# A two-block transformer kernel: the loads of stacked q and k parts issued by SP instead of ACT, with wider stores and more buffers

## The chip, the cores and the metric

The kernel runs on one core of one Trainium2 chip. The metric is the device time of one execution in microseconds (us); the time before is the median of three runs.

## The reference

Eight sequences of 512 tokens with 512 features (float32) go through two transformer blocks, each modulated by a condition vector. The first block has one attention head over all 512 features and an MLP with a GELU after both layers. The second has 16 heads of 32 features with a rotary embedding on q and k, an output projection and an ordinary MLP. Cut to the part that the change touches, the attention of the second block:

```python
xn = layer_norm(x, norm1_g, norm1_b) * (1 + scale_msa) + shift_msa
q, k, v = [(xn @ W).reshape(B, N, 16, 32).transpose(0, 2, 1, 3) for W in (Wq, Wk, Wv)]
q = q * cos + rotate_half(q) * sin
k = k * cos + rotate_half(k) * sin
attn = softmax(einsum('bhnd,bhmd->bhnm', q, k) * 32 ** -0.5)
out = einsum('bhnm,bhmd->bhnd', attn, v).transpose(0, 2, 1, 3).reshape(B, N, C) @ Wo
x = x + gate_msa * out
```

## The kernel before

There are four stages: `PA` (attention of the first block), `PB` (its MLP), `PC` (attention of the second block, written as the function `heads` of each engine) and `PD` (its MLP). Precision is kept by splitting every operand into a high and a low part and adding three products (`product`, L1207 to L1209). Each engine has its own program; semaphores join them, and on each engine instructions run in the order in which they are written. That holds for the transfers too: SP and ACT each issue theirs between their other steps, so a transfer's wait holds up all that stands behind it on that engine.

The change touches `heads` alone. There a counter `at` runs over *halves*: head `E` of 128 (8 sequences with 16 heads) has the halves `2E` and `2E+1`, a sequence has 32. A group `G` is four heads, 8 halves. In each half TensorE (PE) does, for different heads: two score products (`scores`, L1440), two transposed score products with the row of maxima folded in (`scores_t`, L1453), four products with v (`attend`, L1467 and L1468), and half of a projection unit (`unit_half`, L1207 to L1209, six matmuls). `UNIT_START` says in which half a unit (q, k, v or output piece) begins.

The steps around the change:

- **Stacks.** After a q or k unit, DVE applies the rotary factors (L861, L863, L878), ACT and DVE make the high and low part in `NAT` (L1087, L882), and ACT stores both to DRAM (`store_parts`, L1137, 512 KB). One half later at the earliest ACT loads them back as stacked operands `QT`, `KT` of 96 rows (`load_stacks`, L1147, three loads of 256 KB). It first waits at L1146 for the store to land (`c_nst`). `STACK_LOADS` sets the halves of the loads, counted from the sequence's first half.
- **Maxima.** DVE takes each row's maximum (L889), transposes them (L895), and SP moves them as four small rows into `QT` (L463); `scores_t` waits for that.
- **Head output.** ACT copies the product with v out of its PSUM bank (`copy_out`, L1095) into `SLD`, one buffer; DVE adds the parts (L903), which frees the bank for the next head; SP moves the row of denominators to `DEN` (L470). The next `copy_out` waits for this transfer.
- **Normalising a group.** DVE inverts the denominators (L910), SP stores them to DRAM (L475), waits for that in the next half, and loads them back into `RC`, each row repeated over 32 partitions (L493, one transfer); DVE multiplies (`normalise`, L915). SP's other transfers stand behind its wait, DVE's other steps behind L915.

Other names of the rows below: L300 loads the next q or k weights on ACT, L571 and L866 to L872 are steps of POOL and DVE without which the next unit can't start, and L362, L450 and L454 are SP's loads of gates and residual tiles and its stores of tiles.

Of the kernel before, what the change touches and what calls it, by code (L numbers as in the profile page):

```python
# [18 lines left out]
F32 = mybir.dt.float32  # L19
# [6 lines left out]
P = 128  # L26
# [40 lines left out]
            UNIT_START[HALVES * (_n + 1) + 9 + 2 * _t] = ("o", _n, _t)  # L67
UNIT_TURN = {UNIT_START[_at]: _i for _i, _at in enumerate(sorted(UNIT_START))}
N_UNITS = len(UNIT_TURN)
STACK_LOADS = [(0, 0, -9), (1, 0, -7), (0, 1, 0), (1, 1, 0), (0, 2, 7), (1, 2, 9), (0, 3, 16), (1, 3, 16)]  # L70
FIRST_HALF, LAST_HALF = -15, NP + 11


# [31 lines left out]
def build(nc, a):  # L105
    ctx = ExitStack()
    with ctx:
# [70 lines left out]
        XR = [f(4096 + 512 * i, 512) for i in range(TT)]  # L178
        OA = [f(5120, 512), f(5632, 512)]
        TMP_C = f(6144, 512)  # L180
        SLD = F[0:2 * HD + 1, 6656:7168]
        RT = [f(7680, 512), f(8192, 512)]
        RS_C, PERM = f(8704, 512), f(9216, P)
        RC = f(9728, 512)
        PE = [f(10240, 2, 512), f(11264, 2, 512)]

# [28 lines left out]
        MN = [nc.alloc_sbuf_tensor_at(f"minus_max_{i}", [P, 32], F32R, offset=mod_at + 128 * i) for i in range(2)]  # L215
        MT = [nc.alloc_sbuf_tensor_at(f"minus_max_T_{i}", [P, 32], F32, offset=mod_at + 256 + 128 * i) for i in range(2)]

        PS = ctx.enter_context(nc.psum_tensor("psum", [P, 8, 512], F32))
        VECQ, VECK, VECB1 = 80, 84, 88

# [1 line left out]
        x_mid = [nc.dram_tensor(f"x_after_{c}", (B, S, D), F32, kind="Internal").ap() for c in "abc"]  # L222
        gates_d = nc.dram_tensor("gates", (4, B, D), F32, kind="Internal").ap()
        inv_rows = nc.dram_tensor("inverse_rows", (2, HG, S), F32, kind="Internal").ap()
        stack_d = nc.dram_tensor("stack_parts", (2, 2, HD, HG, 2, S), F32, kind="Internal").ap()
        wqk_d = nc.dram_tensor("qk_weights_split", (P, 2, 2 * KC, B, 64), F32, kind="Internal").ap()
        x_in = [a["x"], *x_mid]
        x_out = [*x_mid, a["out"]]
# [78 lines left out]
        def _(sp):  # L307
# [128 lines left out]

            def heads():

                def load_tile(n, t):

                    if t < 2 and n == 0:
                        sp.wait_ge(stored, 16 * stored_turn(PC, 0))
                    elif t < 2:
                        sp.wait_ge(c_xst[t], 32 * n)
                    elif n < B - 1:
                        sp.wait_ge(c_xst[t % 2], 32 * n + 16)
                    else:
                        sp.wait_ge(c_ol, KC * B)
                    i = t if n == B - 1 else t % 2
                    sp.dma_start(XR[i], x_in[PC][n, P * t:P * t + P, :]).then_inc(c_xr[i], 16)  # L450

                def store_tile(n, t):
                    sp.wait_ge(res_done, TT * seq(PC, n) + t + 1)
                    sp.dma_start(x_out[PC][n, P * t:P * t + P, :], XR[t if n == B - 1 else t % 2]).then_inc(c_xst[t % 2], 16)  # L454

                for at in range(FIRST_HALF, LAST_HALF):
                    n, j = at // HALVES, at % HALVES
                    if at % 2 == 0:
                        E = at // 2 + 1
                        if 0 <= E < NH:  # L460
                            sp.wait_ge(c_mt, E + 1)
                            for s in range(TT):
                                sp.dma_start(QT[E % 8][96:97, P * s:P * s + P].bitcast(F32), MT[E % 2][s::32]).then_inc(c_row[E % 2], 16)  # L463
                        E = at // 2 - 2
                        if 0 <= E < NH:
                            G, q = E // HG, E % HG
                            if q == 0:
                                since(sp, c_deni, G - 1)
                            sp.wait_ge(c_ocp, E + 1)
                            sp.dma_start(DEN[:, G % 2, q], SLD[2 * HD:2 * HD + 1, :]).then_inc(c_den[q], 16)  # L470
                        E = at // 2 - 3
                        if 0 <= E < NH and E % HG == HG - 1:
                            G = E // HG
                            sp.wait_ge(c_deni, G + 1)
                            sp.dma_start(inv_rows[G % 2].rearrange("q (p i) -> p q i", i=S // P), DENI[:, G % 2]).then_inc(c_denst, 16)  # L475
                        if at == -10:
                            sp.wait_ge(c_tab_t, 2)
                            load_ln(PC, 1)
                        if j == 2 and 1 <= n <= B:
                            sp.wait_ge(res_done, TT * seq(PC, n - 1))  # L480
                            load_gate(PC, n - 1)
                        if at == NP - 14:
                            for s_ in c_nst:
                                sp.wait_ge(s_, 16 * KC * B)
                        if at >= NP - 14 and at < NP - 6:
                            load_unit(W_FIRST[PD] + (at - NP + 14) // 2)
                    else:
                        E = (at - 7) // 2
                        if 0 <= E < NH and E % HG == HG - 1:
                            G = E // HG  # L490
                            sp.wait_ge(c_denst, 16 * (G + 1))
                            since(sp, c_on, G)
                            sp.dma_start(RC, inv_rows[G % 2].unsqueeze(1).broadcast_to([HG, HD, S])).then_inc(c_rcld, 16)  # L493
                        if 1 <= n < B:
                            if j == 5:
                                load_tile(n - 1, 0)
                                load_tile(n - 1, 1)
                            if j in (13, 15, 17, 19):
                                store_tile(n - 1, (j - 13) // 2)
# [89 lines left out]
        def _(dve):  # L589
# [245 lines left out]
            def heads():  # L835
# [12 lines left out]
                    dve.memset(MN[i][:].bitcast(F32), 0.0).then_inc(c_ones, 1)  # L848

                for b in range(2):  # L850
                    cols = [x.rearrange("p (h r) -> p h r", r=HD) for x in (PERM, ID_F[:])]
                    dve.tensor_copy(cols[0][:, :, HD // 2 * b:HD // 2 * (b + 1)], cols[1][:, :, 1 - b::2]).then_inc(c_ones, 1)

                def evacuate(unit):
# [42 lines left out]
                def sum_head(E):  # L897

                    G, q = E // HG, E % HG
                    if q == 0:  # L900
                        since(dve, c_ol, G - 1)
                    dve.wait_ge(c_ocp, E + 1)
                    dve.tensor_tensor(OA[G % 2][HD * q:HD * (q + 1)], PS[HD:2 * HD, 6, :], SLD[0:HD], ALU.add).then_inc(c_oadd, 1)  # L903

                def invert(G):

# [3 lines left out]
                    dve.reciprocal(DENI[:, G % 2], DEN[:, G % 2]).then_inc(c_deni, 1)  # L910

                def normalise(G):
                    dve.wait_ge(c_rcld, 16 * (G + 1))
                    dve.wait_ge(c_oadd, HG * (G + 1))
                    dve.tensor_tensor(OA[G % 2], OA[G % 2], RC, ALU.mult).then_inc(c_on, 1)  # L915

# [69 lines left out]
        def _(act):  # L986
# [83 lines left out]
            def heads():  # L1070
# [18 lines left out]
                def copy_out(E):  # L1089

                    act.wait_ge(c_att, 2 * E + 2)
                    since(act, c_oadd, E - 1)
                    if E >= 1:
                        act.wait_ge(c_den[(E - 1) % HG], 16 * ((E - 1) // HG + 1))
                    act.activation(SLD, PS[0:2 * HD + 1, 6, :], ACT.Identity).then_inc(c_ocp, 1)  # L1095

                def exponential(at):

# [34 lines left out]
                def store_parts(w, G):  # L1133

                    act.wait_ge(c_ql, 2 * G + w + 1)
                    since(act, c_stk[w][G % 2], 48 * (G // 2))
                    act.dma_start(stack_d[w, G % 2].rearrange("i q a f -> q i (a f)"), NAT[:, 2 * w:2 * w + 2, :].bitcast(F32)).then_inc(c_nst[w], 16)  # L1137

                def load_stacks(w, G):

                    act.wait_ge(c_nst[w], 16 * (G + 1))
                    since(act, c_st, 8 * G - 8)
                    base = 18944 + 4096 * (G % 2)
                    for copy in range(3):
                        part = (0, 0, 1)[copy] if w == 0 else (0, 1, 0)[copy]
                        dst = R[HD * copy:HD * copy + HD, base:base + 4096].rearrange("i (q w f) -> i q w f", q=HG, w=2)[:, :, w]  # L1146
                        act.dma_start(dst.bitcast(F32), stack_d[w, G % 2, :, :, part]).then_inc(c_stk[w][G % 2], 16)  # L1147

                for at in range(FIRST_HALF, LAST_HALF):
                    n, j = at // HALVES, at % HALVES  # L1150
# [24 lines left out]
                    unit = UNIT_START.get(at - 5)  # L1175
                    if unit and unit[0] in "qk":
                        store_parts("qk".index(unit[0]), KC * unit[1] + unit[2])
                    for w, g, when in STACK_LOADS:
                        m, k = (at - when) // HALVES, (at - when) % HALVES
                        if k == 0 and 0 <= m < B:  # L1180
                            load_stacks(w, KC * m + g)
                    unit = UNIT_START.get(at - 2)
                    if unit and unit[0] in "qk":
                        u = rotary(*unit)
# [18 lines left out]
        def _(pe):  # L1203
# [190 lines left out]
            def heads():  # L1394
# [76 lines left out]
                def permute(u, at):  # L1471

                    pe.wait_ge(c_uev, units_done("qk"[u % 2], u // 2 // KC, u // 2 % KC))
                    since(pe, c_max, min(at + 4, 2 * NH))
                    pe.matmul(PS[:, 0, :], PERM, RS_C, start=True, stop=True).then_inc(c_perm, 1)

                def transpose_next(n, ks):

# [92 lines left out]
```

## Time and profile before

| | |
|---|---|
| median of 3 runs | 3440.54 us (3434.31 to 3447.2) |
| the profiled execution | 3467.06 us |
| its span, first to last instruction | 3465.2 us |
| PE busy | 3047.3 us (88%) |
| DVE, ACT, POOL busy | 42%, 36%, 26% |
| mean granted TensorE clock | 0.95 |
| stage `PC` | about 1350 to 2730 us |

The profile is of one execution. A wait's row gives the instruction that waited, what released it, the sum, how often and the longest. In the chain of waits each piece is the one that the end hung on at that time. A transfer's "us to landing" runs from its issue to its last byte. The granted clock is 1.00 at 2.4 GHz and 0.50 at 1.2 GHz.

### The profile page before, as it was taken

What the parts mean: (1) busy time and instruction counts of PE and PEld (TensorE: products, weight loads), DVE (VectorE), ACT (ScalarE), POOL (GpSimd) and SP (SyncE); (2) the same over time, 40 slices, a digit from 0 to 9 for tenths busy, and PEclk for the clock granted to TensorE, in tenths of its full rate; (3) what the DMA queues carried; (4) which work ended last, traced back from release to release, by engine and by line L of the source; (5) the groups of instructions that cost most, each with busy time, mean ns of one, the idle gap of its engine ahead of it and who ended that gap; (6) DMA issues with size and microseconds to landing.
All of it is one profiled execution on the core that took longest, in us unless ns stands there. A gap on an engine that the chain in (4) does not pass through costs nothing.

```text
span 3465.2 us, 35824 instructions
## 1 busy us (share of the span) xinstructions
PE 3047.3 (88%) x12629; PEld 2302.8 (66%) x12629; DVE 1446.5 (42%) x2217; ACT 1247.8 (36%) x1767; POOL 903.3 (26%) x487
## 2 busy tenths in 40 slices
PE   7999999999999996777777777777776899999998
PEld 4788866888888884455555554554454588888887
DVE  4344444422222224555555565555566342222221
ACT  1232322333333232544444445454445322222221
POOL 0010100111110012545454545454545200000000
PEclk9999999999999998889989899998988899999999
DMA  4321222211111124434344444444443321110000
GB/s 174 116 79 39 70 97 98 94 34 34 40 44 48 49 87 117 106 99 124 104 120 104 121 106 123 108 125 107 108 107 92 101 79 40 39 39 32 27 33 28
DMA packets 261236, 285.08 MB, mean 82 GB/s; under 512 B 74256, under 2 KB 156408, under 8 KB 261128
## 3 DMA queue, kind: packets, MB, share of 16 engines
q1 hardware_dynamic: 156856, 159.97, 14.6%
q10 hardware_dynamic: 104272, 123.75, 13.4%
q8 instruction: 59, 0.97, 0.1%
q14 instruction: 49, 0.40, 0.0%
HBM read 211.51 MB, written 71.63 MB: 82 GB/s over the span
## 4 chain that ended last, share of the span: by engine, by line
PE 63%; DMA 17%; DVE 6%; SPq 5%; issue 3%; ACT 3%; POOL 2%; ACTq 2%; DVEq 0%; POOLq 0%
PE psum L1207 19%; PE psum L1209 18%; PE psum L1208 18%; DMA work<-inverse_rows 5%; DMA inverse_rows<-denominators_inv 4%; SPq L463 4%; DMA stack_parts<-rotary_T 3%; PE psum L1230 2%; DVE minus_max L889 2%; PE psum L1440 2%; DMA denominators<-work 2%; DMA pe_operands<-minus_max_T 1%; ACTq L1147 1%; PE psum L1467 1%; PE psum L1453 1%
## 5 line engine op out<-in xcount | busy, mean ns | idle before, releaser
L1207 PE MATMUL psum<-pe_operands 128*128 128x512 f32 x3200 | 1287.1, 402 | 189.0 <-DVE pe_operands L866 60.2
L1209 PE MATMUL psum<-pe_operands 128*128 128x512 f32 x3200 | 1268.5, 396 | 0.0
L1208 PE MATMUL psum<-pe_operands 128*128 128x512 f32 x3200 | 1268.1, 396 | 0.0
L1207 PEld LDWEIGHTS psum<-pe_operands 128*128 128x128 f32 x3200 | 613.2, 192 | 367.8 <-DVE pe_operands L866 72.4
L559 POOL TENSOR_TENSOR pe_operands<-work,pe_operands 128x1024 fp32r<-128x1024 f32 x256 | 615.4, 2404 | 695.0 <-ACT pe_operands L1108 693.6
L1209 PEld LDWEIGHTS psum<-pe_operands 128*128 128x128 f32 x3200 | 613.3, 192 | 133.0
L1208 PEld LDWEIGHTS psum<-pe_operands 128*128 128x128 f32 x3200 | 614.3, 192 | 125.1
L804 DVE TENSOR_TENSOR pe_operands<-work,pe_operands 128x512 fp32r<-128x512 f32 x256 | 187.8, 734 | 996.1 <-ACT pe_operands L1060 996.1
L889 DVE TENSOR_REDUCE minus_max<-psum 128x2 fp32r<-128x1024 f32 x256 | 312.5, 1221 | 211.0 <-PE psum L1440 210.5
L1103 ACT ACTIVATE work<-psum 128x1024 f32<-128x1024 f32 x256 | 262.0, 1023 | 282.7 <-PE psum L1453 253.4
L544 POOL TENSOR_TENSOR work<-work 128x512 f32<-128x512 f32 x96 | 127.8, 1351 | 698.6 <-DVE work L833 403.5
L1467 PE MATMUL psum<-pe_operands 128*68 128x512 f32 x512 | 233.3, 456 | 69.2 <-DVE work L903 69.1
L1108 ACT ACTIVATE pe_operands<-psum 128x1024 fp32r<-128x1024 f32 x256 | 260.9, 1019 | 0.0
L1453 PE MATMUL psum<-pe_operands 97*128 97x512 f32 x512 | 183.7, 443 | 84.0 <-DMA pe_operands<-minus_max_T 84.0
L1057 ACT ACTIVATE work<-psum 128x512 f32<-128x512 f32 x128 | 76.6, 598 | 472.7 <-PE psum L1209 472.7
L1057 ACT ACTIVATE work<-psum,vectors_T 128x512 f32<-128x512 f32 x128 | 88.1, 689 | 428.0 <-PE psum L1209 428.0
L530 POOL TENSOR_TENSOR rstd<-var_eps,minus_half 128x4 f32<-128x4 f32 x32 | 33.4, 1043 | 763.4 <-DVE var_eps L689 762.6
L1468 PE MATMUL psum<-pe_operands 128*68 128x512 f32 x512 | 216.9, 424 | 0.0
L1440 PE MATMUL psum<-pe_operands 96*128 96x512 f32 x512 | 185.2, 446 | 26.7 <-ACT work L1124 12.6
L1453 PEld LDWEIGHTS psum<-pe_operands 97*128 97x128 f32 x512 | 106.6, 215 | 124.1 <-DMA pe_operands<-minus_max_T 100.6
L1095 ACT ACTIVATE work<-psum 65x512 f32<-65x512 f32 x128 | 75.8, 592 | 297.9 <-issue 126.7
L1467 PEld LDWEIGHTS psum<-pe_operands 128*68 128x68 f32 x512 | 77.1, 151 | 155.2 <-DVE work L903 119.3
(103 smaller groups left out, 2204.3 us busy)
## 6 DMA issues: line engine op xcount, KB each, us to landing
pe_operands<-stack_parts ACTq DMA_DIRECT2D x192, 256.0 KB, 4.6
stack_parts<-rotary_T ACTq DMA_DIRECT2D x64, 512.0 KB
pe_operands<-qk_weights_split ACTq DMA_DIRECT2D x62, 512.0 KB, 5.2
work<-in_x SPq DMA_DIRECT2D x16, 1024.0 KB, 6.4
work<-x_after_a SPq DMA_DIRECT2D x16, 1024.0 KB, 7.0
weight_stage<-in_W SPq DMA_DIRECT2D x64, 256.0 KB, 3.0
work<-x_after_c SPq DMA_DIRECT2D x15, 1024.0 KB, 5.9
conditioning_weights<-in_Wc SPq DMA_DIRECT2D x6, 2048.0 KB, 11.7
```

Of the source, the lines that this page charges most:

```text
L559: pool.tensor_tensor(PTL[at % 3], PE[at % 2], PTH[at % 3].bitcast(F32), ALU.subtract).then_inc(c_pl, 1)
L804: dve.tensor_tensor(HL[j % 4], HID[j % 4], HH[j % 4].bitcast(F32), ALU.subtract).then_inc(m_lo[phase], 1)
L889: dve.tensor_reduce(MN[E % 2][:, 2 * i:2 * i + 2], PS[:, 0:2, :], AX.X, ALU.max, negate=True).then_inc(c_max, 1)
L1103: act.activation(PE[at % 2], PS[:, 2 + 2 * (at % 2):4 + 2 * (at % 2), :], ACT.Exp, scale=SCALE1).then_inc(c_exp, 1)
L1108: act.activation(PTH[at % 3], PS[:, 2 + 2 * (at % 2):4 + 2 * (at % 2), :], ACT.Exp, scale=SCALE1).then_inc(c_hi, 1)
L1207: pe.matmul(out, xh, wh, start=start, stop=False)
L1208: pe.matmul(out, xh, wl, start=False, stop=False)
L1209: return pe.matmul(out, xl, wh, start=False, stop=stop)
L1440: mm = pe.matmul(PS[:, x, :], QT[E % 8][0:96, P * s:P * s + P], KT[E % 8][0:96], start=True, stop=True)
L1453: mm = pe.matmul(PS[:, 2 + 2 * (at % 2) + x, :], KT[E % 8][0:97, P * t:P * t + P], QT[E % 8][0:97], start=True, stop=True)
L1467: pe.matmul(PS[0:VW, 6, :], v, PTH[at % 3][:, x], start=i + x == 0, stop=False)
L1468: mm = pe.matmul(PS[0:VW, 6, :], v, PTL[at % 3][:, x], start=False, stop=i + x == 2)
```

## The change

The loads of the stacks move from ACT's program to SP's, behind the rows of maxima and ahead of the denominators, in even halves: four of eight loads one half later. The scratch tensor `stack_parts` has head before feature, so that the store is one transfer over 128 rows on both sides. `SLD` has two buffers, so `copy_out` of head E waits for the denominators of head E-2. The load of `RC` is four transfers of 32 rows. `PERM` moves to make room.

```diff
-STACK_LOADS = [(0, 0, -9), (1, 0, -7), (0, 1, 0), (1, 1, 0), (0, 2, 7), (1, 2, 9), (0, 3, 16), (1, 3, 16)]
+STACK_LOADS = [(0, 0, -8), (1, 0, -6), (0, 1, 0), (1, 1, 0), (0, 2, 8), (1, 2, 10), (0, 3, 16), (1, 3, 16)]
...
-        SLD = F[0:2 * HD + 1, 6656:7168]
+        SLD = [F[0:2 * HD + 1, at:at + 512] for at in (6656, 9216)]
...
-        stack_d = nc.dram_tensor("stack_parts", (2, 2, HD, HG, 2, S), F32, kind="Internal").ap()
+        stack_d = nc.dram_tensor("stack_parts", (2, 2, HG, HD, 2, S), F32, kind="Internal").ap()
...
+                def load_stacks(w, G):
+
+                    sp.wait_ge(c_nst[w], 16 * (G + 1))
+                    since(sp, c_st, 8 * G - 8)
...
+                        sp.dma_start(dst.bitcast(F32), stack_d[w, G % 2, :, :, part].rearrange("q i f -> i q f")).then_inc(c_stk[w][G % 2], 16)
...
+                        for w, g, when in STACK_LOADS:
+                            m, k = (at - when) // HALVES, (at - when) % HALVES
+                            if k == 0 and 0 <= m < B:
+                                load_stacks(w, KC * m + g)
                         E = at // 2 - 2
...
-                            sp.dma_start(DEN[:, G % 2, q], SLD[2 * HD:2 * HD + 1, :]).then_inc(c_den[q], 16)
+                            sp.dma_start(DEN[:, G % 2, q], SLD[E % 2][2 * HD:2 * HD + 1, :]).then_inc(c_den[q], 16)
...
-                            sp.dma_start(RC, inv_rows[G % 2].unsqueeze(1).broadcast_to([HG, HD, S])).then_inc(c_rcld, 16)
+                            for r_ in range(HG):
+                                sp.dma_start(RC[HD * r_:HD * r_ + HD], inv_rows[G % 2, r_].partition_broadcast(HD)).then_inc(c_rcld, 16)
...
-                    dve.wait_ge(c_rcld, 16 * (G + 1))
+                    dve.wait_ge(c_rcld, 64 * (G + 1))
...
-                    if E >= 1:
-                        act.wait_ge(c_den[(E - 1) % HG], 16 * ((E - 1) // HG + 1))
-                    act.activation(SLD, PS[0:2 * HD + 1, 6, :], ACT.Identity).then_inc(c_ocp, 1)
+                    if E >= 2:
+                        act.wait_ge(c_den[(E - 2) % HG], 16 * ((E - 2) // HG + 1))
+                    act.activation(SLD[E % 2], PS[0:2 * HD + 1, 6, :], ACT.Identity).then_inc(c_ocp, 1)
...
-                    act.dma_start(stack_d[w, G % 2].rearrange("i q a f -> q i (a f)"), NAT[:, 2 * w:2 * w + 2, :].bitcast(F32)).then_inc(c_nst[w], 16)
+                    act.dma_start(stack_d[w, G % 2].rearrange("q i a f -> (q i) (a f)"), NAT[:, 2 * w:2 * w + 2, :].bitcast(F32)).then_inc(c_nst[w], 16)
```

ACT's program from the store of a q unit's parts in half 6 of a sequence to the head copy-out of half 8, before (`rotary_T` is `NAT`, the brackets hold the semaphores waited for):

```order
L1137 DMA stack_parts<-rotary_T 4x32x1024 [waits c_stack_q_0,c_rotary_lo]
L1087 ACTIVATE rotary_T<-work 128x512 [waits c_k_parts_stored,c_rotary]
L1103 ACTIVATE work<-psum 128x1024 [waits c_probs_lo,c_scores_T]
L1108 ACTIVATE pe_operands<-psum 128x1024 [waits c_attended]
L1147 DMA pe_operands<-stack_parts 32x4x512 [waits c_scores_T,c_q_parts_stored]
L1147 DMA pe_operands<-stack_parts 32x4x512 x2
L300 DMA pe_operands<-qk_weights_split 128x8x128 [waits c_units]
L1095 ACTIVATE work<-psum 65x512 [waits c_denominators_1,c_attn_summed,c_attended]
```

The same stretch of ACT's program with the change:

```order
L1154 DMA stack_parts<-rotary_T 128x1024 [waits c_stack_q_0,c_rotary_lo]
L1104 ACTIVATE rotary_T<-work 128x512 [waits c_k_parts_stored,c_rotary]
L1120 ACTIVATE work<-psum 128x1024 [waits c_probs_lo,c_scores_T]
L1125 ACTIVATE pe_operands<-psum 128x1024 [waits c_attended]
L302 DMA pe_operands<-qk_weights_split 128x8x128 [waits c_units]
L1112 ACTIVATE work<-psum 65x512 [waits c_denominators_0,c_attn_summed,c_attended]
```

The three loads and the wait for the store's landing are gone from ACT, the store runs over 128 rows in place of 4 by 32, and the copy-out waits for the denominators of the head before the last one.

SP's program in the halves 26 to 29 of a sequence, before (`minus_max_T` are the rows of maxima):

```order
L463 DMA pe_operands<-minus_max_T_57 1x4x32 [waits c_max_T]
L463 DMA pe_operands<-minus_max_T_57 1x4x32 x3
L470 DMA denominators<-work 128x1x4 [waits c_attn_copied]
L463 DMA pe_operands<-minus_max_T_58 1x4x32 [waits c_max_T]
L463 DMA pe_operands<-minus_max_T_58 1x4x32 x3
L470 DMA denominators<-work 128x1x4 [waits c_attn_copied,c_denominators_inverted]
L475 DMA inverse_rows<-denominators_inv 128x4x4 [waits c_denominators_inverted]
L493 DMA work<-inverse_rows 128x1x512 [waits c_attn_normalised,c_denominators_inv_stored]
```

The same halves of SP's program with the change:

```order
L475 DMA pe_operands<-minus_max_T_57 1x4x32 [waits c_max_T]
L475 DMA pe_operands<-minus_max_T_57 1x4x32 x3
L449 DMA pe_operands<-stack_parts 32x4x512 [waits c_scores_T,c_k_parts_stored]
L449 DMA pe_operands<-stack_parts 32x4x512 x2
L486 DMA denominators<-work 128x1x4 [waits c_attn_copied]
L475 DMA pe_operands<-minus_max_T_58 1x4x32 [waits c_max_T]
L475 DMA pe_operands<-minus_max_T_58 1x4x32 x3
L486 DMA denominators<-work 128x1x4 [waits c_attn_copied,c_denominators_inverted]
L491 DMA inverse_rows<-denominators_inv 128x4x4 [waits c_denominators_inverted]
L510 DMA work<-inverse_rows 32x512 [waits c_attn_normalised,c_denominators_inv_stored]
L510 DMA work<-inverse_rows 32x512 x3
```

A wait for the store and three loads now stand between the rows of maxima and the denominators, and four loads of inverses in place of one.

## Rows read from the trace of the kernel before

**Rows 1.** Page: busy us (share of the span) and instructions of each engine.
```profile
PE 3047.3 (88%) x12629; PEld 2302.8 (66%) x12629; DVE 1446.5 (42%) x2217; ACT 1247.8 (36%) x1767; POOL 903.3 (26%) x487
```

**Rows 2.** Windows, stage `PC` and two parts: length, busy by engine, clock, DMA share, GB/s.
```profile
1350.00:2730.00 1380.00, 1039.21 (x3748) 696.87 (x3748) 772.48 (x1026) 670.84 (x828) 700.82 (x324) 0.89 0.41 108
1400.00:1500.00 100.00, 66.34 (x222) 41.86 (x222) 45.01 (x61) 47.97 (x60) 48.88 (x22) 0.81 0.39 102
2200.00:2300.00 100.00, 75.78 (x296) 51.00 (x297) 58.50 (x81) 51.29 (x64) 53.20 (x26) 0.97 0.39 104
```

**Rows 3.** Waits of all engines, 1350 to 2730 us (total us, times, longest).
```profile
DVE work L915 <- DMA work<-inverse_rows: 143.2, 31, 10.3
ACT work L1095 <- issue: 126.7, 23, 8.6
ACT work L1095 <- DMA denominators<-work: 121.0, 41, 5.4
...
PE psum L1453 <- DMA pe_operands<-minus_max_T: 84.0, 35, 4.5
...
PE psum L1467 <- DVE work L903: 69.1, 51, 6.5
...
PE psum L1207 <- DVE pe_operands L866: 58.8, 22, 9.4
...
ACT work L1095 <- PE psum L1209: 45.7, 7, 7.2
...
PE psum L1207 <- DVE work L863: 43.2, 14, 9.1
...
PE psum L1207 <- DVEq L872: 19.4, 7, 4.9
...
PE psum L1440 <- DMA pe_operands<-stack_parts: 7.0, 1, 7.0
```

**Rows 4.** Chain of waits, 2069 to 2100 us (start, us, what).
```profile
2069.26 11.79 DMA stack_parts<-rotary_T
...
2084.44 9.96 DMA stack_parts<-rotary_T
```

**Rows 5.** Windows: stack loads in flight; then a store of parts alone.
```profile
1876.00:1880.00 4.00, 3.11 (x13) 1.78 (x12) 1.68 (x3) 1.91 (x3) 2.70 (x1) 1.00 0.97 226
1919.00:1923.00 4.00, 2.14 (x9) 1.80 (x10) 4.00 (x6) 0.86 (x1) 2.71 (x2) 1.00 0.25 99
```

**Rows 6.** Transfers by line, 1350 to 2730 us (KB each, median us to landing).
```profile
pe_operands<-stack_parts ACTq DMA_DIRECT2D x186, 256.0 KB, 4.7
...
x_after_c<-work SPq DMA_DIRECT2D x28, 256.0 KB, 4.3
...
denominators<-work SPq DMA_DIRECT2D x128, 2.0 KB, 5.0
work<-gates SPq DMA_DIRECT2D x8, 256.0 KB, 4.4
```

**Rows 7.** SP's time line, rows of maxima issued after a store at 2002.22.
```profile
2003.20 4.84 SPq L463 DMA_DIRECT2D pe_operands<-minus_max_T  x4
...
2010.31 2.10 SPq L463 DMA_DIRECT2D pe_operands<-minus_max_T  x4
```

**Rows 8.** Chain of waits, 1700 to 2050 us: a group's inverses, two groups.
```profile
1941.40 8.12 DMA inverse_rows<-denominators_inv
1949.53 5.28 DMA work<-inverse_rows
...
1984.48 3.57 DMA inverse_rows<-denominators_inv
1988.07 6.66 DMA work<-inverse_rows
```

**Rows 9.** SP's own waits, 1350 to 2730 us.
```profile
SPq L463 <- DVE minus_max_T L895: 658.4, 111, 42.3
```

**Rows 10.** The stack loads' issue on ACT (duration ns min/median/max).
```profile
L1147 ACTq DMA_DIRECT2D pe_operands<-stack_parts x192: 551/620/1531, 1333.1 to 2652.9; - x192
```

More of the change, by code:

```diff
@@ L180, in build @@
         TMP_C = f(6144, 512)
-        SLD = F[0:2 * HD + 1, 6656:7168]
+        SLD = [F[0:2 * HD + 1, at:at + 512] for at in (6656, 9216)]
         RT = [f(7680, 512), f(8192, 512)]
-        RS_C, PERM = f(8704, 512), f(9216, P)
+        RS_C = f(8704, 512)
         RC = f(9728, 512)
@@ L216, in build @@
         MT = [nc.alloc_sbuf_tensor_at(f"minus_max_T_{i}", [P, 32], F32, offset=mod_at + 256 + 128 * i) for i in range(2)]
+        PERM = nc.alloc_sbuf_tensor_at("row_permutation", [P, P], F32, offset=mod_at + 512)
         PS = ctx.enter_context(nc.psum_tensor("psum", [P, 8, 512], F32))
@@ L437, in heads @@
             def heads():
+                def load_stacks(w, G):
+                    sp.wait_ge(c_nst[w], 16 * (G + 1))
+                    since(sp, c_st, 8 * G - 8)
+                    base = 18944 + 4096 * (G % 2)
+                    for copy in range(3):
+                        part = (0, 0, 1)[copy] if w == 0 else (0, 1, 0)[copy]
+                        dst = R[HD * copy:HD * copy + HD, base:base + 4096].rearrange("i (q w f) -> i q w f", q=HG, w=2)[:, :, w]
+                        sp.dma_start(dst.bitcast(F32), stack_d[w, G % 2, :, :, part].rearrange("q i f -> i q f")).then_inc(c_stk[w][G % 2], 16)
                 def load_tile(n, t):
@@ L850, in heads @@
                 for b in range(2):
-                    cols = [x.rearrange("p (h r) -> p h r", r=HD) for x in (PERM, ID_F[:])]
+                    cols = [x.rearrange("p (h r) -> p h r", r=HD) for x in (PERM[:], ID_F[:])]
                     dve.tensor_copy(cols[0][:, :, HD // 2 * b:HD // 2 * (b + 1)], cols[1][:, :, 1 - b::2]).then_inc(c_ones, 1)
@@ L902, in sum_head @@
                     dve.wait_ge(c_ocp, E + 1)
-                    dve.tensor_tensor(OA[G % 2][HD * q:HD * (q + 1)], PS[HD:2 * HD, 6, :], SLD[0:HD], ALU.add).then_inc(c_oadd, 1)
+                    dve.tensor_tensor(OA[G % 2][HD * q:HD * (q + 1)], PS[HD:2 * HD, 6, :], SLD[E % 2][0:HD], ALU.add).then_inc(c_oadd, 1)
                 def invert(G):
@@ L1136, in store_parts @@
                     since(act, c_stk[w][G % 2], 48 * (G // 2))
-                    act.dma_start(stack_d[w, G % 2].rearrange("i q a f -> q i (a f)"), NAT[:, 2 * w:2 * w + 2, :].bitcast(F32)).then_inc(c_nst[w], 16)
[L1139 to L1147, printed above, removed]
+                    act.dma_start(stack_d[w, G % 2].rearrange("q i a f -> (q i) (a f)"), NAT[:, 2 * w:2 * w + 2, :].bitcast(F32)).then_inc(c_nst[w], 16)
                 for at in range(FIRST_HALF, LAST_HALF):
@@ L1177, in heads @@
                         store_parts("qk".index(unit[0]), KC * unit[1] + unit[2])
[L1178 to L1181, printed above, removed]
                     unit = UNIT_START.get(at - 2)
@@ L1474, in permute @@
                     since(pe, c_max, min(at + 4, 2 * NH))
-                    pe.matmul(PS[:, 0, :], PERM, RS_C, start=True, stop=True).then_inc(c_perm, 1)
+                    pe.matmul(PS[:, 0, :], PERM[:], RS_C, start=True, stop=True).then_inc(c_perm, 1)
                 def transpose_next(n, ks):
```

## The prediction

> **What bounds the kernel now.** I read the page first: PE is busy for 88% of the span, no other engine above 42% [rows 1], so time is won where PE stands still or runs slowly. The windows then tell where that is. In stage `PC`, 1380 us long, PE is busy for 1039.21 us, so it idles for 341, and the granted clock is 0.89 against a mean of 0.95 for the whole run [rows 2]. No engine is full there: DVE, the next, works for 772 of the 1380 us. So `PC` isn't bound by the throughput of any engine; it is bound by waits.
>
> The list of waits names them [rows 3]. PE waits 84.0 us for rows of maxima (L1453), 69.1 us for the sum that frees the bank of head outputs (L1467), and 58.8, 43.2 and 19.4, together 121.4 us, for DVE to empty the bank of a projection unit (L1207). One step further back, ACT's copy-out L1095 waits 121.0 us for a denominators' transfer and 126.7 us in "issue", and DVE's L915 stands for 143.2 us on the load of the inverses. The "issue" is explained by the chain of waits: at 2069 and at 2084 us the end hangs for 11.79 and 9.96 us on a store of parts [rows 4], because ACT, having issued it, must see it land before it may load the stacks, and nothing behind that on ACT moves.
>
> Why a 512 KB store takes ten us is in two windows. While stack loads are in flight the 16 DMA engines are busy for 0.97 of the time and move 226 GB/s; while a store of parts is alone, the share is 0.25 and the rate 99 GB/s [rows 5]. It runs on a quarter of the engines, and small transfers that need those engines are late with it: four rows of maxima issued right behind a store took 4.84 us to issue, against 2.10 us for the next four [rows 7], and a store of inverses took 8.12 us in one group and 3.57 in another [rows 8].
>
> **The change part by part.** The sum is made in PE time of `PC`, against the profiled execution's 3467.06 us.
>
> *The wider store.* Old and new store move the same 512 KB; the new one begins with 128 rows on both sides, as the tile stores do, which move 256 KB in 4.3 us [rows 6]. At 226 in place of 99 GB/s its data takes 2.3 us and not 5.3. This acts on the 84.0 us of L1453, 35 waits of 2.4 us on average; the stretched issue behind a store cost 4.84 - 2.10 = 2.7 us [rows 7], so that one cause could make nearly all of them. I take 60 us; the ends are 0 (the rows are late for another reason) and 84.
> The trace can't say what fixes the number of engines. The Trainium skill, "DMA: Bandwidth & Descriptors", section "Why a DMA increments its semaphore by 16 and not by 1", says that it is the largest number up to 16 that divides the slowest dimension of both sides; by that it is 4 before, which the share of 0.25 bears out, and 16 now, which no run so far shows.
>
> *ACT freed of loads and landings, two buffers of `SLD`.* The copy-out's waits were 121.0 + 126.7 + 45.7 us; the first two go, since ACT no longer waits for a landing nor issues 192 loads at a median of 620 ns [rows 10], and head E's copy waits for a transfer issued two heads ago. What stays is 45.7 of 293.4, a sixth. The same share of the 69.1 us of L1467 leaves 11, so 58 us go. Ends: 20 (the copy is late for the sum's sake) and 69. Nothing else that hangs on ACT is costed: its exponentials wait for PE.
>
> *The load of inverses in four pieces.* Now it lands 5.28 to 6.66 us after the store of the inverses [rows 8]. The nearest row for a load that is repeated over partitions is the gates', 4.4 us [rows 6]; four issues at about 0.56 us each put the last piece 1.7 us later than one would be, but it is a quarter of the size, so I take about 5 us. That is 1 to 1.5 us less, and the store ahead of it loses the 4 us that it has in the bad groups. With that, L915's 143.2 us, 4.6 per group, should be halved, though DVE now arrives sooner because the other stalls are gone. I take half of the 121.4 us behind it, 60; the ends are 0 and 121.
> Against four pieces speaks the Trainium skill, same page, section "Rules for kernel authors": transfers to disjoint parts of the partitions gain nothing over one large transfer. By that alone this term would be about 0; the rule supposes that the one transfer uses all engines.
>
> *PE's wait for a stack.* 7.0 us before, and gone with the store. But four of eight loads come one half later. A k load in half 10 or 26 follows four rows (2.10 us) and takes three issues (0.62 each) and 4.7 us to land, some 8.7 us after the maxima are ready [rows 6, 7, 10]; PE needs it two halves later, 10.8 us (1380 / 256 = 5.4 each). It will be just in time: I charge 1.5 us for each of 16, 24 us (ends 0 and 4.7 each, 75), and take off the 7.
>
> *SP's queue.* 192 issues of 0.62 us are 119 us more on SP, which waits for the maxima for 658.4 us [rows 9]: cover enough, except for what stands right behind a load. The denominators of a group's last head do so in halves 10 and 26 (1 us each for 16), and the next maxima stand behind six loads in halves 0 and 16 (1 us each for 16): 32 us. Ends: 0 and the rival below.
>
> *PE's clock.* PE's busy time per matmul was 66.34 / 222 = 0.299 us where the clock was 0.81 and 75.78 / 296 = 0.256 at 0.97 [rows 2]: 0.27 us per unit of clock. With fewer long idles I expect 0.92 in place of 0.89, 0.008 us for each of 3748 matmuls, 30 us. Ends: 0 and 60 (0.95).
>
> The sum is -60 - 58 - 60 - 7 + 24 + 32 - 30 = -159, say 160 us, or 3307 us for the profiled execution, which was 26.5 us above the median of the runs. The same gain from 3440.54 us gives **3280 us**.
>
> **The rivals.**
>
> *SP's queue becomes the bound (slower).* Six places of a sequence, 48 in all, have loads on SP ahead of other transfers: 32 with three loads, 16 with six. If transfers of one queue are served in their order, rows of maxima issued while a load is in flight land after it, and `scores_t` waits. Were each place to cost a load's landing, 4.7 us, or twice that behind six, it would be 32 x 4.7 + 16 x 9.4 = 301 us, against 215 gained in the other terms: 3527 us. It decides from 4.5 us lost per place (215 / 48). For it: these loads were on the other queue until now. Against: the next rows are issued 7 us later [rows 7], when three loads have all but landed.
> The Trainium skill states that order of service, "DMA: Bandwidth & Descriptors", section "Queues, rings and completion order": an engine takes descriptors of one ring in order, and goes round between rings. By it a row behind a load in flight waits, one on another queue did not; no row of this trace shows either.
>
> *The inverses take the place of what goes.* Three transfers in a row and the halves between them are a fixed latency for each group. If DVE reaches L915 earlier by as much as the rest gains, that term is 0 and ACT's is halved: 60 + 29 + 7 - 56 + 15 = 55 us, 3385 us. For it: L915 waited for that load in 31 of the 32 groups [rows 3].
>
> *More goes than I count.* If stores were behind nearly all of it: 75 + 65 + 90 + 7 + 60 - 45 = 252 us, 3190 us. For it: the stretch at a clock of 0.97 [rows 2] shows what PE does where long idles are missing.
>
> *The change doesn't do what it says.* If the store still keeps a quarter of the engines, SP instead of ACT waits ten us for it, with the maxima behind: of the gains 58 + 7 stay and about 50 are charged, some 3425 us.
>
> **How the numbers follow.** Forecast 0.55 (its own range 3230 to 3330), more goes 0.20, inverses 0.15, SP's queue 0.05, no wider store 0.05. The range of 3190 to 3390 leaves out half of "more goes" and the last two, 0.20. About 0.5%, 17 us, is what a measurement of this kernel can tell from no change. Faster by over that: 0.55 + 0.20 + 0.15 = 0.90; within it the narrow store, 0.05; slower 0.05.
>
> **What would show it.** In the changed kernel's profile: windows with a store alone at a DMA share near 1, not 0.25; no piece of ten us of `stack_parts` in the chain; L1095 waiting for PE, not for denominators; L1453's wait near 25 us; L915's wait near 70; `PC`'s clock near 0.92; a new wait of L1440 for a stack of some 24 us. The prediction is wrong if L1453 waits as long as before or longer, or if L915's sum grows and L1207 keeps its 121 us.

## The result, and the profile after

The changed kernel takes 3158.99 us (median of 4 runs, 3156.72 to 3164.05), against 3443.87 us for the kernel before beside it: a ratio of 0.918, 95% interval 0.915 to 0.920. It is faster by 285 us where 160 were forecast, and 31 us below the range. The direction was right, and so was the cause that the prediction started from, the narrow store; the sizes of several terms were not, and the point-by-point section below names them.

The page of the profiled execution (busy us and share of the span of each engine) [rows 1] and the windows of stage `PC` [rows 2] say where it went:

```profile
PE 2956.8 (94%) x12629; PEld 2244.7 (71%) x12629; DVE 1474.4 (47%) x2217; ACT 1245.4 (39%) x1767; POOL 908.0 (29%) x487
```

```profile
1340.00:2430.00 1090.00, 956.30 (x3773) 644.26 (x3772) 803.75 (x1031) 670.72 (x830) 706.51 (x325) 0.97 0.51 137
...
1716.40:1717.60 1.20, 0.00 (x0) 0.00 (x0) 1.13 (x3) 0.30 (x1) 0.83 (x1) 1.00 0.89 362
```

`PC` takes 1090 us and not 1380: that is 290 of the 309 us between the two profiled executions (3467.06 and 3158.37 us). PE's idle time in it fell from 1380 - 1039 = 341 to 1090 - 956 = 134 us, by 207. The other 83 us are busy time: nearly the same matmuls ran at a granted clock of 0.97 in place of 0.89. The second row is a store of parts with nothing of size beside it: 0.89 of the DMA engines and 362 GB/s, where the old store had 0.25 and 99 [rows 5].

The waits in `PC` (total us, times, longest), with the counterparts of [rows 3]:

```profile
DVE work L932 <- DMA work<-inverse_rows: 35.7, 26, 5.7
...
PE psum L1470 <- DVE work L920: 35.4, 37, 3.5
PE psum L1478 <- DVE minus_max L906: 33.1, 24, 1.5
...
DVE denominators_inv L927 <- DMA denominators<-work: 17.9, 13, 2.5
...
PE psum L1210 <- POOL pe_operands L588: 17.3, 7, 2.6
PE psum L1210 <- DVE pe_operands L883: 11.4, 15, 1.0
...
PE psum L1443 <- DMA pe_operands<-stack_parts: 7.0, 5, 1.7
...
PE psum L1210 <- DVE work L880: 5.3, 15, 0.6
...
PE psum L1456 <- DMA pe_operands<-minus_max_T: 3.2, 3, 1.5
...
ACT work L1112 <- DMA denominators<-work: 2.0, 5, 0.7
```

Maxima: 84.0 to 3.2 us. The projection units' bank: 121.4 to 16.7 (11.4 + 5.3; the third wait, on DVE's queue, is gone). The head sum: 69.1 to 35.4. Copy-out's wait for denominators: 121.0 to 2.0, and its 126.7 us of "issue" have no counterpart. DVE's wait for the inverses: 143.2 to 35.7. Two rows of the kernel before belong beside these; the first fell (to 17.3), the second grew (to 33.1), as PE now reaches the rotary permutation before DVE has emptied its bank:

```profile
PE psum L1207 <- POOL pe_operands L571: 32.8, 7, 4.8
...
PE psum L1475 <- DVE minus_max L889: 10.6, 10, 1.2
```

In the chain of waits from 1700 to 1850 us no piece of `stack_parts` is left [rows 4], and no transfer of over six us. From the issue of a group's store of inverses to the landing of the last of their four loads it is 8.0 us in the group shown (1702.75 to 1710.77) and 6.9 and 7.9 in the two others of this stretch, against 13.4 and 10.3 in [rows 8]. The longest piece is the denominators', which stands behind three loads on SP:

```profile
1702.75 3.63 DMA inverse_rows<-denominators_inv
1708.15 2.62 DMA work<-inverse_rows
1728.38 5.94 DMA denominators<-work
```

### The profile page after: what moved, and what is told of

Its sections match the earlier page's. It is cut to its first block, busy times and chain, and to the rows that moved or that the text cites. A ratio compares the mean times of both kernels' runs of the same rounds, so it can differ in the third digit from the quotient of the medians.

```text
span 3156.5 us, 35919 instructions
## 1 busy us (share of the span) xinstructions
PE 2956.8 (94%) x12629; PEld 2244.7 (71%) x12629; DVE 1474.4 (47%) x2217; ACT 1245.4 (39%) x1767; POOL 908.0 (29%) x487
## 4 chain that ended last, share of the span: by engine, by line
PE 68%; DVE 11%; DMA 6%; issue 5%; POOL 3%; ACT 3%; SPq 3%; ACTq 0%; DVEq 0%; POOLq 0%
PE psum L1210 20%; PE psum L1212 19%; PE psum L1211 19%; DVE minus_max L906 4%; POOL pe_operands L576 2%; PE psum L1233 2%; DMA inverse_rows<-denominators_inv 2%; DMA work<-inverse_rows 2%; PE psum L1443 2%; SPq L475 1%; PE psum L1470 1%; DMA denominators<-work 1%; PE psum L1471 1%; PE psum L1478 1%; PE psum L1456 1%
## 5 line engine op out<-in xcount | busy, mean ns | idle before, releaser
L1210 PE MATMUL psum<-pe_operands 128*128 128x512 f32 x3200 | 1269.8, 397 | 65.7 <-POOL pe_operands L588 17.3
L1212 PE MATMUL psum<-pe_operands 128*128 128x512 f32 x3200 | 1252.2, 391 | 0.0
L1211 PE MATMUL psum<-pe_operands 128*128 128x512 f32 x3200 | 1252.1, 391 | 0.0
L1210 PEld LDWEIGHTS psum<-pe_operands 128*128 128x128 f32 x3200 | 603.3, 189 | 240.4 <-DVE work L880 28.8
L576 POOL TENSOR_TENSOR pe_operands<-work,pe_operands 128x1024 fp32r<-128x1024 f32 x256 | 624.9, 2443 | 368.4 <-ACT pe_operands L1125 368.1
L1212 PEld LDWEIGHTS psum<-pe_operands 128*128 128x128 f32 x3200 | 603.9, 189 | 128.9
L1211 PEld LDWEIGHTS psum<-pe_operands 128*128 128x128 f32 x3200 | 604.6, 189 | 122.0
L561 POOL TENSOR_TENSOR work<-work 128x512 f32<-128x512 f32 x96 | 127.7, 1352 | 698.6 <-DVE work L850 403.5
L1470 PE MATMUL psum<-pe_operands 128*68 128x512 f32 x512 | 223.8, 437 | 39.0 <-DVE work L920 35.4
L1471 PE MATMUL psum<-pe_operands 128*68 128x512 f32 x512 | 208.2, 407 | 0.0
L1443 PE MATMUL psum<-pe_operands 96*128 96x512 f32 x512 | 172.2, 418 | 20.6 <-ACT work L1141 8.2
L1456 PE MATMUL psum<-pe_operands 97*128 97x512 f32 x512 | 165.4, 405 | 3.3 <-DMA pe_operands<-minus_max_T 3.2
L1077 ACT ACTIVATE pe_operands<-work 128x512 fp32r<-128x512 f32 x256 | 161.9, 632 | 8.2
L557 POOL TENSOR_TENSOR work<-work 128x512 f32<-128x512 f32 x32 | 44.7, 1396 | 373.4 <-ACT work L1085 373.4
## 6 DMA issues: line engine op xcount, KB each, us to landing
conditioning_weights<-in_Wc SPq DMA_DIRECT2D x6, 2048.0 KB, 11.4
```

Of the source, the lines that this page charges most:

```text
L576: pool.tensor_tensor(PTL[at % 3], PE[at % 2], PTH[at % 3].bitcast(F32), ALU.subtract).then_inc(c_pl, 1)
L1210: pe.matmul(out, xh, wh, start=start, stop=False)
L1211: pe.matmul(out, xh, wl, start=False, stop=False)
L1212: return pe.matmul(out, xl, wh, start=False, stop=stop)
L1443: mm = pe.matmul(PS[:, x, :], QT[E % 8][0:96, P * s:P * s + P], KT[E % 8][0:96], start=True, stop=True)
L1456: mm = pe.matmul(PS[:, 2 + 2 * (at % 2) + x, :], KT[E % 8][0:97, P * t:P * t + P], QT[E % 8][0:97], start=True, stop=True)
```

## The experiments

The change has four separable parts: *store* (new layout, wide store), *sp* (loads on SP, later halves), *buffer* (two `SLD`), *pieces* (inverses in four loads). Each was undone alone and done alone, and four more kernels answer questions that came up. Ratios are to the kernel before, run beside each of them.

| kernel | us | ratio, 95% interval | clock in `PC` |
|---|---|---|---|
| the change | 3158.99 | 0.918 (0.915 to 0.920) | 0.97 |
| without store | 3432.04 | 0.997 (0.995 to 0.999) | 0.88 |
| without sp | 3202.53 | 0.931 (0.928 to 0.934) | 0.95 |
| without buffer | 3298.11 | 0.959 (0.956 to 0.963) | 0.92 |
| without pieces | 3232.86 | 0.939 (0.936 to 0.942) | 0.94 |
| store alone | 3265.45 | 0.951 (0.948 to 0.954) | 0.93 |
| sp alone | 3508.60 | 1.021 (1.017 to 1.025) | 0.86 |
| buffer alone | 3427.54 | 0.997 (0.995 to 0.998) | 0.89 |
| pieces alone | 3468.36 | 1.009 (1.007 to 1.011) | 0.88 |
| store and sp | 3359.74 | 0.978 (0.974 to 0.981) | 0.89 |
| four stores of 32 rows, old layout | 3176.89 | 0.925 (0.923 to 0.927) | 0.97 |
| denominators first | 3170.84 | 0.923 (0.920 to 0.926) | 0.96 |
| one buffer, denominators first | 3173.23 | 0.924 (0.921 to 0.927) | 0.95 |

**Without the wide store.**

```diff
-        stack_d = nc.dram_tensor("stack_parts", (2, 2, HG, HD, 2, S), F32, kind="Internal").ap()
+        stack_d = nc.dram_tensor("stack_parts", (2, 2, HD, HG, 2, S), F32, kind="Internal").ap()
...
-                    act.dma_start(stack_d[w, G % 2].rearrange("q i a f -> (q i) (a f)"), NAT[:, 2 * w:2 * w + 2, :].bitcast(F32)).then_inc(c_nst[w], 16)
+                    act.dma_start(stack_d[w, G % 2].rearrange("i q a f -> q i (a f)"), NAT[:, 2 * w:2 * w + 2, :].bitcast(F32)).then_inc(c_nst[w], 16)
```

> The changed kernel with the old layout of the scratch tensor: the store again begins with 4 rows on the DRAM side. Theory A (the narrow store is behind most stalls): most of the 285 us comes back, 3330 to 3420 us; a store alone shows a DMA share of 0.25 and lands after about ten us, SP waits for it at the stack loads, and PE waits for maxima (L1453's counterpart) for over 50 us. Theory B (ACT's place in the chain is behind them, and a store that nobody waits for at once may be slow): under 3230 us.

3432.04 us: only 0.3% faster than the kernel before, though the three other parts are in place. Theory A was right of the cause, and its range (up to 3420) still too careful. A row of windows with a store and little beside it, and the waits over the whole span:

```profile
1771.00:1773.00 2.00, 2.00 (x12) 1.42 (x11) 1.47 (x3) 1.84 (x3) 2.00 (x2) 1.00 0.26 84
```

```profile
DVE work L932 <- DMA work<-inverse_rows: 174.8, 25, 11.6
...
PE psum L1456 <- DMA pe_operands<-minus_max_T: 127.4, 44, 5.7
```

The store is back at a DMA share of a quarter. But theory A's wait of SP at the stack loads is small, five waits with 18.8 of the 25.9 us in one:

```profile
SPq L449 <- DMA stack_parts<-rotary_T: 25.9, 5, 18.8
```

So here the loss isn't in waiting for the store's landing: other transfers, the maxima and the inverses, are late beside the store.

**Four stores of 32 rows, in the old layout.** This asks whether the addresses or the number of engines matter.

```diff
-                    act.dma_start(stack_d[w, G % 2].rearrange("i q a f -> q i (a f)"), NAT[:, 2 * w:2 * w + 2, :].bitcast(F32)).then_inc(c_nst[w], 16)
+                    for q in range(HG):
+                        act.dma_start(stack_d[w, G % 2, :, q].rearrange("i a f -> i (a f)"), NAT[HD * q:HD * q + HD, 2 * w:2 * w + 2, :].rearrange("p a f -> p (a f)").bitcast(F32)).then_inc(c_nst[w], 16)
```

> The changed kernel with the old layout of the scratch tensor, but each store of parts is four transfers of 32 rows (128 KB), which begin with 32 rows on both sides. Theory A (the narrow store holds back the small transfers because it sits on few DMA engines): 3165 to 3210 us, slower than 3159 by the three more issues per store on ACT (64 x 3 x 0.35 to 0.6 us, 65 to 110 us of ACT time, mostly covered); a store's stretch shows a DMA share near 1, and the wait for maxima stays under 15 us. Rival (the layout itself is what matters, by the pieces' addresses in DRAM): near 3432 us, like the changed kernel with the old layout and one store. The issue of a stack load took 0.43 us with the new layout and 0.61 us with the old one: if the layout sets that, it is 0.6 us here.

3176.89 us, 18 us (0.6%) above the change, with 4.8 us of waits for maxima. The four transfers of one store, together:

```profile
1723.50:1725.00 1.50, 0.07 (x1) 0.08 (x2) 1.40 (x4) 0.24 (x1) 1.19 (x1) 1.00 0.90 221
```

So the old layout is harmless once a store's transfers begin with 32 rows on both sides. The last sentence held too: the load's issue is a matter of layout (last section).

**Without sp.** `load_stacks` and its loop go back to ACT, behind `store_parts`, with the old halves (queue and halves weren't tried apart).

```diff
-STACK_LOADS = [(0, 0, -8), (1, 0, -6), (0, 1, 0), (1, 1, 0), (0, 2, 8), (1, 2, 10), (0, 3, 16), (1, 3, 16)]
+STACK_LOADS = [(0, 0, -9), (1, 0, -7), (0, 1, 0), (1, 1, 0), (0, 2, 7), (1, 2, 9), (0, 3, 16), (1, 3, 16)]
...
-                        sp.dma_start(dst.bitcast(F32), stack_d[w, G % 2, :, :, part].rearrange("q i f -> i q f")).then_inc(c_stk[w][G % 2], 16)
+                        act.dma_start(dst.bitcast(F32), stack_d[w, G % 2, :, :, part].rearrange("q i f -> i q f")).then_inc(c_stk[w][G % 2], 16)
```

> The changed kernel with the stack loads back on ACT, in their old halves; wide store, two buffers and four pieces stay. Theory A: the store lands after 3.3 us, so ACT waits little; 3160 to 3200 us. Theory B: ACT's 192 issues (0.62 us each, 119 us) and its waits for landings are in the path: 3250 us or more, with copy-out waits in issue of over 60 us.

3202.53 us, at the top of A's range and just past it: 1.4% above the change. Copy-out shows no large wait; what came back are pieces of many waits. POOL's rose by 11.5 us, that for maxima by 18:

```profile
PE psum L1210 <- POOL pe_operands L574: 28.8, 7, 4.8
...
PE psum L1456 <- DMA pe_operands<-minus_max_T: 21.1, 8, 2.8
```

**Without buffer.** `SLD` is one tile again.

```diff
-                    if E >= 2:
-                        act.wait_ge(c_den[(E - 2) % HG], 16 * ((E - 2) // HG + 1))
-                    act.activation(SLD[E % 2], PS[0:2 * HD + 1, 6, :], ACT.Identity).then_inc(c_ocp, 1)
+                    if E >= 1:
+                        act.wait_ge(c_den[(E - 1) % HG], 16 * ((E - 1) // HG + 1))
+                    act.activation(SLD, PS[0:2 * HD + 1, 6, :], ACT.Identity).then_inc(c_ocp, 1)
```

> The changed kernel with one buffer for the copied head output. The copy waits for the denominators' transfer of the head before, which now stands behind the stack loads on SP. Theory A: transfers are quick once stores are wide, 3170 to 3210 us. Theory B (the buffer is a part of its own): PE's wait for the summed head goes back from 35 to about 70 us or more, 3220 us and up.

Theory B: 3298.11 us, 139 us (4.4%) above the change.

```profile
ACT work L1110 <- DMA denominators<-work: 200.1, 41, 8.1
...
PE psum L1468 <- DVE work L918: 127.3, 61, 8.8
```

That is more than the kernel before had (121.0 and 69.1 us, [rows 3]), although stores are wide now. The suspect is SP's queue, where the denominators stand behind the stack loads.

**One buffer, denominators first; and denominators first alone.** Both move one loop:

```diff
-                        for w, g, when in STACK_LOADS:
...
                             sp.dma_start(DEN[:, G % 2, q], SLD[E % 2][2 * HD:2 * HD + 1, :]).then_inc(c_den[q], 16)
+                        for w, g, when in STACK_LOADS:
```

> The changed kernel with one buffer for the copied head output, and on SP the denominators' transfer ahead of the stack loads of its half. With one buffer and the loads ahead it took 3298 us. Theory A (one buffer costs 139 us because that transfer stands behind the loads on SP's queue): most of the loss goes, 3165 to 3215 us, and the copy's wait for denominators falls from 200 us to under 60. Rival (the transfer's own landing of 2 to 3 us is what a single buffer exposes): 3260 us or more, the wait over 120 us.

> The changed kernel, with the denominators' transfer ahead of the stack loads on SP. Theory A (with two buffers the loads ahead of it cost next to nothing; DVE's inversion waited 17.9 us for it): 3145 to 3165 us. Rival (the loads come too late behind the wait for the copy, PE waits for stacks): 3170 us and up, with more than 20 us of waits for stacks.

With one buffer it is theory A, 3173.23 us against 3298.11 with the loads ahead:

```profile
ACT work L1110 <- DMA denominators<-work: 25.8, 22, 4.1
```

The suspicion is shown: with one buffer, issuing a transfer of 2 KB right behind the loads cost 125 us. In the kernel without buffer the 45 denominators' transfers issued right behind a load take a median of 6.4 us to land and the other 83 take 2.0; with the denominators first, the median of all 128 is 2.0. That it must be the same queue isn't shown: without sp, where the loads are on ACT's, the 26 transfers that happen to be issued while a load is in flight take a median of 5.4 us too, and the other 102 take 2.0.

With two buffers the same move brings nothing: 3170.84 us, 12 more than the change, the two intervals just touching. That is 6 us above theory A's range, and the waits for stacks stay under the rival's 20 us, so neither was quite right. The inversion's wait goes from 17.9 to 1.5 us, and PE's wait for stacks from 7.0 to 13.1:

```profile
PE psum L1443 <- DMA pe_operands<-stack_parts: 13.1, 7, 3.0
```

The two kernels of this pair agree within their intervals: in the changed kernel the second buffer is worth something only because the loads stand ahead.

**Without pieces.**

```diff
-                            for r_ in range(HG):
-                                sp.dma_start(RC[HD * r_:HD * r_ + HD], inv_rows[G % 2, r_].partition_broadcast(HD)).then_inc(c_rcld, 16)
+                            sp.dma_start(RC, inv_rows[G % 2].unsqueeze(1).broadcast_to([HG, HD, S])).then_inc(c_rcld, 16)
```

> The changed kernel with the inverses loaded in one transfer again. Theory A: the one transfer takes some 5.3 us instead of about 4 for four pieces, DVE's wait for it rises from 36 us by 32 groups x 1.3 us to about 80, and PE sees a part: 3175 to 3200 us. Rival (four pieces gain nothing, as the cover by other halves is enough): within 10 us of 3159.

3232.86 us: more than either theory. DVE's wait rose from 35.7 to 90.2 us, about as expected, but PE's waits for DVE at the projection units rose by more: the two rows from 26.4 us in the change (whole span) to 74.8, and the third, on DVE's queue, is back with 16.7. PE's clock fell to 0.94:

```profile
DVE work L931 <- DMA work<-inverse_rows: 90.2, 32, 7.4
...
PE psum L1209 <- DVE work L879: 38.0, 21, 5.0
PE psum L1209 <- DVE pe_operands L882: 36.8, 16, 4.8
...
PE psum L1209 <- DVEq L888: 16.7, 7, 5.4
```

What four loads change shows where the inverses' load has only rows of maxima beside it. The one load is itself narrow, with a DMA share of 0.26 and 101 GB/s like the old store; four of them in the change have 0.55 and 137:

```profile
1410.80:1412.80 2.00, 1.15 (x4) 0.47 (x4) 0.29 (x1) 1.62 (x3) 2.00 (x3) 1.00 0.26 101
```

```profile
1407.07:1408.57 1.50, 1.50 (x5) 0.94 (x3) 0.47 (x1) 1.50 (x4) 1.01 (x1) 0.59 0.55 137
```

**Each part alone.** The edits are the lines of the change's diff, one part at a time, on the kernel before.

> The kernel before with the wide store and the new layout alone: loads on ACT, one buffer, one load of the inverses. Theory A1 (the parts pay only together, the store first among them): undoing sp, buffer and pieces cost 43, 139 and 74 us one at a time, so the store alone gives 285 - 256 = 30 us if these add, 3410 us. Theory A2 (the store is behind most of it by itself, and the others are shadows of one another): 3280 to 3350 us. Waits for maxima under 30 us in both; copy-out's waits for denominators stay over 100 us in A1.

> The kernel before with two buffers for the copied head output alone. Undone from the changed kernel it cost 139 us. Theory A1 (under the narrow store it can't pay): 3390 to 3445 us, since the store's landing and the inverses set the pace. Rival (it pays on its own what it costs when undone): 3300 us.

> The kernel before with the inverses loaded in four pieces alone. Undone from the changed kernel it cost 74 us. Theory A1: four pieces over all engines must still pass the engines that a narrow store holds, 3400 to 3445 us. Rival (it pays on its own): 3370 us.

> The kernel before with the stack loads issued by SP alone, in the halves of the change: narrow store, one buffer, one load of the inverses. Theory A (under the narrow store SP takes over ACT's wait, and the maxima and denominators stand behind it): 3450 to 3540 us, slower than before by up to 3%, with PE's wait for maxima over 100 us. Rival (ACT's freedom outweighs it): 3400 us or less.

The store alone brings 171 us; theory A1 falls, and A2 was still too careful. PE's wait for the head sum is down from 69.1 to 28.7 us without a second buffer and with the loads still on ACT, and copy-out's "issue" from 126.7 to 6.6. Its waits:

```profile
DVE work L915 <- DMA work<-inverse_rows: 103.9, 32, 7.1
...
ACT work L1095 <- DMA denominators<-work: 39.1, 25, 4.2
...
PE psum L1467 <- DVE work L903: 28.7, 31, 5.9
...
PE psum L1453 <- DMA pe_operands<-minus_max_T: 14.1, 8, 2.5
...
ACT work L1095 <- issue: 6.6, 9, 0.9
```

The other three bring next to nothing alone, or harm. The buffer gains 0.3%. Four pieces under a narrow store are *slower* by 0.9%, which neither side expected: DVE's wait for the inverses went to 168.1 us (151.1 over the whole span before). Why four are worse there than one isn't shown. Loads on SP alone are slower by 2.1%, as theory A had it, with maxima and above all denominators late:

```profile
ACT work L1109 <- DMA denominators<-work: 401.9, 82, 11.0
...
PE psum L1453 <- DMA pe_operands<-minus_max_T: 100.9, 37, 6.0
```

**Store and sp together.**

> The kernel before with the wide store and the loads on SP, one buffer and one load of the inverses. The wide store alone took 3265 us. Theory A (loads on SP delay the transfer for which a single buffer waits): slower than the store alone, 3290 to 3350 us, with the copy's wait for denominators up from 39 to over 150 us. Rival (the move to SP gains by itself what it gained last, 43 us): 3225 us.

Theory A, and 10 us above its range: 3359.74 us, 94 us slower than the store alone. The 45 transfers of denominators issued right behind a load take a median of 6.2 us to land and the other 83 2.1; with the store alone the median of all is 2.2:

```profile
ACT work L1109 <- DMA denominators<-work: 204.6, 50, 7.8
...
PE psum L1467 <- DVE work L917: 122.2, 59, 8.6
```

No kernel tried is faster than the change.

## Why the prediction was right or wrong, point by point

The step that failed is the sizing of the sum, and three of its terms make most of the miss: PE's clock was to give 30 us and gave 83, DVE's work at the projection units was to give 60 and gave 105, and the 56 us charged for stacks just in time and for SP's queue didn't come due. That waits behind a narrow store set the pace was right.

- **What bounds `PC`: right.** Waits set its pace, and the narrow store was behind most of them: alone it brings 171 of 285 us, and without it 0.3% is left.
- **The wider store: cause right, term too small.** Of the 84.0 us of L1453, 60 were to go; 81 went, 70 of them with the store alone. What was wrong besides the size is how the sum was cut: one wait, one cause. The store alone also took copy-out's wait for denominators from 121.0 to 39.1 us and DVE's for the inverses from 151.1 (whole span) to 103.9, which the sum credited to other parts. The number of engines is as the Trainium skill's rule says ("DMA: Bandwidth & Descriptors", section "Why a DMA increments its semaphore by 16 and not by 1"): a share of 0.25 for 4 rows, 0.89 for 128.
- **ACT freed, two buffers: too large.** 58 us at L1467; 34 went (69.1 to 35.4). The store alone takes as much (to 28.7), and so do the other parts without it (18.0 us, where PE waits longer elsewhere): the wait had two causes. "The first two go" was right of ACT's waits, though the store alone takes most of those as well; that PE's share would shrink as much as ACT's was not. The second buffer keeps the loads on SP from undoing it (127.3 us with one).
- **The inverses: too small, and the largest miss but the clock.** 60 of 121.4 us were to go; 105 did. I took half because DVE would arrive sooner. It did, and still waited only 35.7 us: store and loads together took 6.9 to 8.0 us in the chain above, where they took 13.4 and 10.3 [rows 8]; from the store's landing to that of the last load it was 4.2 to 4.4 us, and I had taken 5. Neither part does it alone: with the store alone 91.9 of the 121.4 us stay in `PC`, and without pieces it is 82.1 again. The rule of one large transfer (same page, "Rules for kernel authors") supposes that the one transfer uses all engines, as I wrote; the one load here didn't (0.26), so it doesn't bear on this term. Four pieces are worth 74 us (2.3%) in the change, and under a narrow store they cost 0.9%.
- **A stack just in time: the charge of 24 us wasn't due.** PE waits 7.0 us as before; no wait is over 1.7 us.
- **SP's queue: the charge of 32 us wasn't due, the lateness that the rival saw is real.** With the denominators ahead of the loads the change is no faster. Alone, loads on SP are slower by 2.1%; with the wide store they cost 94 us, and with everything else but the buffer in place, their standing ahead of the denominators costs 125. It decides elsewhere than that rival said: not at the maxima, which come two halves later, but at the denominators right behind the loads. There the sum allowed 1 us for each of 16, and only the second buffer, which I costed for ACT's sake, keeps it that small. The order of service that the Trainium skill gives ("DMA: Bandwidth & Descriptors", section "Queues, rings and completion order") isn't told apart by the runs: right behind the loads on SP the transfer takes 6.2 to 6.5 us to land, but 5.4 us too beside loads on the other queue (without sp), so that what I drew from it, that a transfer on another queue doesn't wait, didn't hold. The rival's sum was also off: it set 301 us against 215 of gains and left out the 24 us charged for stacks; the other terms make 191, so it would have decided from 4.0 us per place.
- **PE's clock: the largest miss.** The slope was right: 0.27 us per matmul and unit of clock, 0.08 units, 3748 matmuls make 81 us, and busy time fell by 83. The level was guessed, 0.92, and came out at 0.97, as PE's idle time fell to 134 us and its longest wait from 9.4 to 3.6. Over the kernels of the table the clock falls almost in step with the time, from 0.97 to 0.86.
- **Not seen:** POOL's steps gave back 15 us (32.8 to 17.3), and PE's permutation took 22 (10.6 to 33.1).

By the terms: clock 53 us more, inverses 45, the two charges 56, maxima 21, POOL 15, less 24 at the head sum, 22 at the permutation and the 7 of the stacks that stayed: 137 us beyond 160, 297 in all against 290 in `PC`. The rival "more goes", at a chance of 0.20, had the direction of this; it counted 252 us and still stopped short, since it took its parts of the rows' sums as before and kept 45 us of charges.

## What to carry to other kernels

Look for the transfer that runs on few engines before anything else: a DMA share of 0.25 while it is alone gives it away, and its price stands at other, small transfers, so that it can't be read from the wait for the transfer itself. The one load of the inverses, at 0.26, was of the same kind, and the forecast missed that. Parts of such a change don't add: here the parts undone one at a time cost 273, 139, 74 and 44 us, 530 together where the whole change is worth 285, while alone three of four bring nothing or harm. When a load moves to another queue, the transfer issued right behind it pays first; either put that one ahead or give it a buffer more.

## What the runs showed of the hardware that wasn't expected

How long a stack load takes to *issue* (the time that SP or ACT is taken up by starting it) depends on the layout of its DRAM side far more than on the engine: with feature before head the median is 620 ns on ACT [rows 10] and 605 ns on SP, with head before feature 454 ns on ACT and 432 ns on SP, for the same 128 pieces of 2 KB each. The rows are of the kernels with four stores (old layout, SP), without sp (new layout, ACT) and of the change (new layout, SP):

```profile
L449 SPq DMA_DIRECT2D pe_operands<-stack_parts x192: 539/605/1717, 1326.5 to 2372.8; - x192
```

```profile
L1150 ACTq DMA_DIRECT2D pe_operands<-stack_parts x192: 309/454/1703, 1326.4 to 2394.4; - x192
```

```profile
L449 SPq DMA_DIRECT2D pe_operands<-stack_parts x192: 303/432/1995, 1325.9 to 2353.8; - x192
```
